# Other engine orders for the last four graphs of a four-layer graph network

**Profiler page.** How to read it: one execution, slowest core, us unless ns; L and a number is a source line. 1 busy time by engine, 2 the same in 40 slices (tenths; PEclk the granted TensorE clock), 3 DMA queues, 4 the chain that set the end, 5 groups by cost and what they waited for, 6 DMA issues and landing times.

```text
span 303.7 us, 6239 instructions; the slowest of 8 cores (299.9 to 303.8 us)
## 1 busy us (share of the span) xinstructions
PE 262.6 (86%) x1908; PEld 190.7 (63%) x1908; DVE 248.3 (82%) x774; ACT 209.4 (69%) x621; POOL 123.0 (40%) x222
## 2 busy tenths in 40 slices
PE   7457899999999999999969899998899999667840
PEld 7345677778787778777746565554666677445610
DVE  2785779879898898888889869998698997989871
ACT  2362787868868597578673746878787886687860
POOL 0015040130603405041083254446566656176885
PEclk9997999999999999999997999999999999999985
DMA  7989990000000000000021033343222122323411
GB/s 163 168 209 347 341 294 22 2 2 2 2 0 2 1 2 2 2 2 0 0 38 36 10 61 69 69 72 69 36 51 55 37 37 41 65 38 66 141 71 69
DMA packets 31169, 20.46 MB, mean 67 GB/s; under 512 B 26144, under 2 KB 27296, under 8 KB 30752
## 3 DMA queue, kind: packets, MB, share of 16 engines
q1 hardware_dynamic: 31136, 20.06, 27.2%
HBM read 11.67 MB, written 2.10 MB: 45 GB/s over the span
## 4 chain that ended last, share of the span: by engine, by line
PE 37%; DVE 23%; issue 10%; POOLq 7%; ACT 7%; POOL 6%; DMA 6%; SPq 2%; DVEq 0%; ACTq 0%
PE bank L86 19%; DVE a_prob L519 7%; DMA a_xt<-in_xt 6%; ACT a_prob L390 5%; PE bank L721 5%; POOLq L821 4%; POOL n_y L1369 3%; PE bank L694 3%; PE bank L683 2%; PE bank L707 2%; PE bank L1249 2%; DVE a_negmax L507 2%; PE bank L1255 2%; POOLq L816 2%; POOL n_shift L823 2%
## 5 line engine op out<-in xcount | busy, mean ns | idle before, releaser
L390 ACT ACTIVATE a_prob<-bank,a_negmax 128x128 f32<-128x128 f32 x128 | 45.0, 378 | 24.0 <-DVE a_negmax L507 24.0
L323 POOL TENSOR_TENSOR a_gate<-a_exp_adj,s_adj 128x256 f32<-128x256 f32 x8 | 6.3, 790 | 84.8 <-ACT a_exp_adj L384 64.4
L86 PE MATMUL bank<-a_xt_hi,a_w_hi 128*128 128x256 f16 x128 | 35.6, 278 | 4.6 <-DVE a_w_lo L564 3.9
L519 DVE SCALAR_TENSOR_TENSOR a_prob<-a_prob,a_weight,a_gate 128x128 f32<-128x128 f32 x128 | 38.5, 362 | 1.1
L86 PE MATMUL bank<-a_xt_lo,a_w_hi 128*128 128x256 f16 x128 | 35.5, 277 | 0.0
L86 PE MATMUL bank<-a_xt_hi,a_w_lo 128*128 128x256 f16 x128 | 35.4, 276 | 0.0
L721 PE MATMUL bank<-a_w_out,a_ctx_t 128*128 128x256 f32 x128 | 30.8, 383 | 0.0
L390 ACT ACTIVATION_READ_ACCUMULATOR a_prob<-bank,a_negmax 128x1 f32 x128 | 27.8, 217 | 0.0
L336 POOL TENSOR_TENSOR a_rstd<-a_veps,s_minus_half 128x1 f32<-128x1 f32 x16 | 9.6, 600 | 41.2 <-DVE a_veps L534 41.1
L721 PEld LDWEIGHTS bank<-a_w_out,a_ctx_t 128*128 128x128 f32 x128 | 23.5, 193 | 3.1
L829 ACT ACTIVATE s_x<-n_y,n_shift,n_rstd 128x256 f32<-128x256 f32 x39 | 23.0, 593 | 3.1 <-POOL n_shift L823 3.1
(11 more groups left out here) (193 smaller groups left out, 771.8 us busy)
## 6 DMA issues: line engine op xcount, KB each, us to landing
a_xt<-in_xt SPq DMA_DIRECT2D x8, 256.0 KB, 14.2
s_x<-in_x SPq DMA_DIRECT2D x2, 1024.0 KB, 16.8
result<-s_x SPq DMA_DIRECT2D x7, 256.0 KB, 2.1
a_w_raw<-in_w_qkv SPq DMA_DIRECT2D x3, 512.0 KB, 6.1
s_adj_t<-in_adj_t SPq DMA_DIRECT2D x1, 1024.0 KB, 19.3
s_adj<-in_adj SPq DMA_DIRECT2D x1, 896.0 KB, 20.8
a_w_out<-in_w_out SPq DMA_DIRECT2D x1, 512.0 KB, 19.3
b_w_in<-in_w SPq DMA_DIRECT2D x1, 512.0 KB, 18.6
```

The lines of the kernel that those rows point to most:

```text
L86: last = nc.tensor.matmul(dst, left[a][kt], right[b][kt], start=i == 0, stop=i == len(passes) - 1)
L390: last = nc.scalar.activation(self.prob[s][:, c, :], self.ps_score[s][:, c * N:(c + 1) * N], ACT.Exp, bias=self.negmax[s][:, c:c + 1], acc ...
L519: last = nc.vector.scalar_tensor_tensor(out=self.prob[s][:, c, :], in0=self.prob[s][:, c, :], scalar=self.weight[s][:, c:c + 1], in1=self. ...
```

**Timings so far.**

| | us |
|---|---|
| measured, median of 3 runs | 306.82 (305.57 to 307.44) |
| the profiled execution's own time | 305.81 |
| span of its slowest core, core 0 | 303.8 |
| spans of the 8 cores | 299.9 to 303.8 |
| busy: PE / DVE / ACT / POOL | 262.6 / 248.3 / 209.4 / 123.0 |
| mean granted clock of TensorE, core 0 | 0.956 of full speed |

**Computes.**

```python
def _L3_gnn_ref(hidden_state, adjacent_matrix, W, a):
    Wh = jnp.einsum('bsi,io->bso', hidden_state, W)
    Wh1 = Wh @ a[:OUT_F, :]
    Wh2 = Wh @ a[OUT_F:, :]
    e = jax.nn.leaky_relu(Wh1 + jnp.swapaxes(Wh2, 1, 2), negative_slope=0.2)
    attention = jnp.where(adjacent_matrix > 0.5, e, -9e15)
    attention = jax.nn.softmax(attention, axis=1)
    h_prime = jnp.einsum('bst,bto->bso', attention, Wh)
    return jax.nn.elu(h_prime)
...
x = _layernorm(x + _L0_gnn_ref(x, nodemask, adj, adj, ...), axis=-1)
x = _layernorm(x + _L1_gnn_ref(x, adj, L1_gnn_W), axis=-1)
x = _layernorm(x + _L2_gnn_ref(x, adj, ...), axis=-1)
x = _layernorm(x + _L3_gnn_ref(x, adj, L3_gnn_W, L3_gnn_a), axis=-1)
```

**Modification.** The slots from graph 15 on get an order of their own on ScalarE and VectorE. VectorE adds the halves of graphs 14 and 15 (GpSimd did), and in slot 15 it takes the reciprocal, the maximum and the scaled features ahead of the part above zero; in slot 16 the scaled features of graph 15 come first too. ScalarE writes the results of graphs 12 and 14 (GpSimd did), and in slot 15 it writes the result of graph 9 behind the attention exponential instead of ahead of the slope. GpSimd keeps the roots. TensorE makes three products of the identity with itself behind the attention product of graph 13 and three behind that of graph 14; nothing reads them. Stores stay in the same runs of graphs, with waits to match.

```diff
--- before.py
+++ after.py
@@ -1263,6 +1263,8 @@
     TAIL = 5
     SLOPE = 0.2
     NEG = -9000000000000000.0
+
+    ENDING = G - 4
     LOADS = 2
 
     def __init__(self, nc, mem, sh, feed, norm, layer0, before):
@@ -1303,10 +1305,11 @@
         for first, count in runs:
             if first == G - 1:
                 sp.wait_ge(self.norm.last_done, 1)
+            elif first >= self.ENDING:
+                sp.wait_ge(self.norm.ln_done, self.FIRST + self.ENDING // 2 + first + count - self.ENDING)
             else:
                 sp.wait_ge(self.even_done, first // 2 + 1)
-                if count == 2:
-                    sp.wait_ge(self.norm.ln_done, self.FIRST + first // 2 + 1)
+                sp.wait_ge(self.norm.ln_done, self.FIRST + first // 2 + 1)
             sp.dma_start(self.sh.dram["result"][:, first:first + count, :], self.sh.x[:, first:first + count, :]).then_inc(self.stored, 16)
         sp.wait_ge(self.stored, 16 * len(runs))
 
@@ -1346,77 +1349,127 @@
                 norm.root(pool, n - 4, 1, shifted=old < G - 1)
             elif old % 2 == 1:
                 norm.root(pool, n - 4, 2)
-            even = old if old == G - 2 else old - 1
-            if old < G - 1 and even % 2 == 0:
-                i = (self.FIRST + even) % Norm.DEPTH
-                pool.drain()
-                nc.gpsimd.tensor_scalar(self.sh.x[:, even, :], norm.y[i][:], norm.rstd[:, i:i + 1], norm.shift[:, i:i + 1], ALU.mult,
-                                        ALU.add).then_inc(self.even_done, 1)
-        if there(g - 2):
-            old = g - 2
-
-            pool.wait_ge(self.eh_done, old + 1)
-            if old < Norm.DEPTH:
-                norm.free(pool, n - 2)
-            elif old % 2 == 0:
-                pool.wait_ge(self.even_done, (old - Norm.DEPTH) // 2 + 1)
-            else:
-                pool.wait_ge(norm.ln_done, self.FIRST + (old - Norm.DEPTH) // 2 + 1)
-            if old == 0:
-
-                pool.wait_ge(norm.y_done, n - 2)
-            pool.wait_ge(self.pos_done, old + 1)
-            nc.gpsimd.tensor_tensor(norm.y[(n - 2) % Norm.DEPTH][:], self.e_h[old % 2], self.pos[old % 2], ALU.add).then_inc(norm.y_done, 1)
+                if old < self.ENDING:
+                    i = (n - 5) % Norm.DEPTH
+                    pool.drain()
+                    nc.gpsimd.tensor_scalar(self.sh.x[:, old - 1, :], norm.y[i][:], norm.rstd[:, i:i + 1], norm.shift[:, i:i + 1], ALU.mult,
+                                            ALU.add).then_inc(self.even_done, 1)
+        if there(g - 2) and g - 2 < G - 2:
+            self.add_halves(pool, nc.gpsimd, g - 2)
+
+    def add_halves(self, eng, ops, g):
+
+        n, norm = self.FIRST + g, self.norm
+        eng.wait_ge(self.eh_done, g + 1)
+        if g < Norm.DEPTH:
+            norm.free(eng, n)
+        elif g % 2 == 0:
+            eng.wait_ge(self.even_done, (g - Norm.DEPTH) // 2 + 1)
+        else:
+            eng.wait_ge(norm.ln_done, self.FIRST + (g - Norm.DEPTH) // 2 + 1)
+        if g == 0:
+            eng.wait_ge(norm.y_done, n)
+        eng.wait_ge(self.pos_done, g + 1)
+        ops.tensor_tensor(norm.y[n % Norm.DEPTH][:], self.e_h[g % 2], self.pos[g % 2], ALU.add).then_inc(norm.y_done, 1)
+
+    def slope(self, act, g):
+        act.wait_ge(self.s_turned, g + 1)
+
+        wait(act, self.e_done, g - 1)
+        self.nc.scalar.activation(self.leaky[g % 2][:], self.ps_s[g % 2][:, 0:N], ACT.Prelu, bias=self.s_col[g % 2][:, 1:2],
+                                  alpha=self.SLOPE).then_inc(self.leaky_done, 1)
+
+    def below_zero(self, act, g):
+        nc, p = self.nc, g % 2
+        act.wait_ge(self.pos_done, g + 1)
+        nc.scalar.activation(self.below[p], self.ps_h[p][:, 0:D], ACT.Relu, scale=-1.0).then_inc(self.below_done, 1)
+        act.wait_ge(self.below_done, g + 1)
+
+        wait(act, self.norm.y_done, self.FIRST + g - 1)
+        nc.scalar.activation(self.e_h[p], self.below[p], ACT.Exp, scale=-1.0).then_inc(self.eh_done, 1)
+
+    def attention(self, act, g):
+        act.wait_ge(self.max_done, g + 1)
+
+        wait(act, self.h_done, g - 1)
+        self.nc.scalar.activation(self.e_att[g % 2][:], self.leaky[g % 2][:], ACT.Exp, bias=self.negmax[g % 2][:],
+                                  accum_out=self.e_sum[g % 2][:]).then_inc(self.e_done, 1)
 
     def scalar(self, act, g):
-        nc, n, p = self.nc, self.FIRST + g, g % 2
-        if there(g - 6) and p == 1 and g - 6 < G - 1:
-            self.norm.result(act, n - 6)
-        if there(g) and p == 0:
+        n, result = self.FIRST + g, self.norm.result
+        if g == G - 1:
+            self.slope(act, g)
+            self.below_zero(act, g - 2)
+            self.attention(act, g)
+            result(act, n - 6)
+            return
+        if g > G - 1:
+            if there(g - 2):
+                self.below_zero(act, g - 2)
+            if g == G:
+                result(act, self.FIRST + self.ENDING - 1)
+            elif g == G + 2:
+                result(act, self.FIRST + self.ENDING)
+                result(act, self.FIRST + self.ENDING + 1)
+            elif g == G + 3:
+                result(act, self.FIRST + G - 2)
+            return
+        if there(g - 6) and g % 2 == 1:
+            result(act, n - 6)
+        if there(g) and g % 2 == 0:
             self.feed.copy_hi(act, n // 2 + 1)
         if there(g):
-            act.wait_ge(self.s_turned, g + 1)
-
-            wait(act, self.e_done, g - 1)
-            nc.scalar.activation(self.leaky[p][:], self.ps_s[p][:, 0:N], ACT.Prelu, bias=self.s_col[p][:, 1:2],
-                                 alpha=self.SLOPE).then_inc(self.leaky_done, 1)
+            self.slope(act, g)
         if there(g - 2):
-
-            act.wait_ge(self.pos_done, g - 1)
-            nc.scalar.activation(self.below[p], self.ps_h[p][:, 0:D], ACT.Relu, scale=-1.0).then_inc(self.below_done, 1)
-            act.wait_ge(self.below_done, g - 1)
-
-            wait(act, self.norm.y_done, n - 2 - 1)
-            nc.scalar.activation(self.e_h[p], self.below[p], ACT.Exp, scale=-1.0).then_inc(self.eh_done, 1)
+            self.below_zero(act, g - 2)
         if there(g):
-            act.wait_ge(self.max_done, g + 1)
-
-            wait(act, self.h_done, g - 1)
-            nc.scalar.activation(self.e_att[p][:], self.leaky[p][:], ACT.Exp, bias=self.negmax[p][:], accum_out=self.e_sum[p][:]).then_inc(self.e_done, 1)
+            self.attention(act, g)
+
+    def column(self, dve, g):
+        dve.wait_ge(self.w_done, g + 1)
+        self.nc.vector.tensor_scalar(self.s_col[g % 2][:], self.ps_w[g % 4][:, D:D + 2], self.w.scale[:, 1:2], None, ALU.mult).then_inc(self.s_done, 1)
+
+    def above_zero(self, dve, g):
+        dve.wait_ge(self.h_done, g + 1)
+
+        wait(dve, self.norm.y_done, self.FIRST + g - 1)
+        self.nc.vector.scalar_tensor_tensor(out=self.pos[g % 2], in0=self.ps_h[g % 2][:, 0:D], scalar=0.0, in1=self.sh.x[:, g, :],
+                                            op0=ALU.max, op1=ALU.add).then_inc(self.pos_done, 1)
+
+    def invert(self, dve, chain, g):
+        dve.wait_ge(self.e_done, g + 1)
+        return chain.mark(self.nc.vector.reciprocal(self.r_sum[:], self.e_sum[g % 2][:]))
+
+    def largest(self, dve, g):
+        dve.wait_ge(self.leaky_done, g + 1)
+        self.nc.vector.tensor_reduce(self.negmax[g % 2][:], self.leaky[g % 2][:], op=ALU.max, axis=AX.X, negate=True).then_inc(self.max_done, 1)
+
+    def share(self, dve, chain, g, inverse):
+        chain.settle(inverse)
+
+        wait(dve, self.h_done, g - 1)
+        self.nc.vector.tensor_scalar(self.wh[g % 2], self.ps_w[g % 4][:, 0:D], self.r_sum[:], self.w.scale[:, 0:1], ALU.mult,
+                                     ALU.mult).then_inc(self.wh_sb, 1)
+
+    def spread_of(self, dve, chain, g):
+        chain.settle(self.norm.statistics(dve, chain, self.FIRST + g))
+        self.norm.variance(self.FIRST + g)
 
     def vector(self, dve, chain, g):
         nc, n, p, norm, old = self.nc, self.FIRST + g, g % 2, self.norm, g - 1
+        if g >= G - 1:
+            self.vector_ending(dve, chain, g)
+            return
         if there(g + 1):
-            dve.wait_ge(self.w_done, g + 2)
-            nc.vector.tensor_scalar(self.s_col[1 - p][:], self.ps_w[(g + 1) % 4][:, D:D + 2], self.w.scale[:, 1:2], None, ALU.mult).then_inc(self.s_done, 1)
+            self.column(dve, g + 1)
         if there(g - 2):
-            dve.wait_ge(self.h_done, g - 1)
-
-            wait(dve, norm.y_done, n - 2 - 1)
-            nc.vector.scalar_tensor_tensor(out=self.pos[p], in0=self.ps_h[p][:, 0:D], scalar=0.0, in1=self.sh.x[:, g - 2, :],
-                                           op0=ALU.max, op1=ALU.add).then_inc(self.pos_done, 1)
+            self.above_zero(dve, g - 2)
         if there(old):
-            dve.wait_ge(self.e_done, old + 1)
-            inverse = chain.mark(nc.vector.reciprocal(self.r_sum[:], self.e_sum[old % 2][:]))
+            inverse = self.invert(dve, chain, old)
```

(41 more changed lines are left out.)

**Forecast.** GpSimd's queue was taken to bound the end of layer 3. Four tasks of about 0.75 us, 3.0 together, would not all come off: 306.8 less 2.5 gives 304.3 us, range 302.8 to 305.7.

**After the run.** Run time went down by 0.61%.

The changed kernel takes 304.77 us (median of 20 runs) against 306.83 us before (median of 20): ratio 0.9939, 95% interval 0.9915 to 0.9963. That is 1.9 us less (1.1 to 2.6). The medians take in all 20 runs and the ratio the fast ones alone, 16 of the 20 with the change, since in the other four one die or both ran at a lower clock and the time was 5% and more longer. The profiled execution's slowest core is core 5, with a span of 301.1 us; it was core 0, with 303.8 us.

A forecast was written before the change was run, and what follows sets the result against it.

The forecast's parts named there:

- The main cause: End of layer 3: GpSimd's queue bounds the kernel; taking two sums and two results off it brings the last result 2.5 us earlier.
- The size of the four tasks: GpSimd's queue at the end of layer 3: two sums and two results, about 0.75 us each with issue, 3.0 us together.
- Graph 13's statistics 0.2 us later, behind the scaled features of graph 15: VectorE's new order: these statistics, ended at 294.30 before, come 0.2 us later, so the pair's roots start from about 294.55.
- The part above zero of graph 13 0.9 us later: VectorE's new order: this part, which ScalarE needs before graph 15's exponential, comes later by about 0.9 us.
- The unread products worth nothing: TensorE's last products: they are to hold the clock, but GpSimd's roots of 12 to 14 are still busy; counted as nothing.

**Why the prediction was right, and where its sum was off.**

**The main cause: right.** The prediction said that GpSimd's queue ends the kernel, and that taking two sums and two results off it is what shortens the time. Times here are counted from a mark that the change doesn't touch, the start of VectorE's last d_s_col, the small scaling of graph 15's score columns, to VectorE's last result, which ends the computation. The kernel with these four moves alone, in the old order and without the unread products, had its last result 2.1 us earlier than the kernel before, on cores at either clock (10.69 instead of 12.82, 11.21 instead of 13.33), and took 0.9933 of its time. The whole change brings 1.84 us on the five cores whose clock had held and 2.35 on the three where it had fallen, and takes 0.9939 of the time. With the two sums alone put back on GpSimd 1.36 us of it was lost, with the two results alone put back 1.48 us. The clock is not the main cause: with the unread products alone added to the kernel before, which held the clock, the last result came at 12.82 us on all eight cores and the time was 0.9986 (0.9953 to 1.0019).

**The size of the four tasks: right as costs, not as gain.** They were put at 0.75 us each, 3.0 together, of which 0.5 was expected not to come off. Measured, the moves alone brought 2.1 of the 3.0: one of the tasks stood in a gap. In the kernel before, GpSimd's sum of graph 14 ran while VectorE still made graph 13's statistics, which the next roots need. On a core with its clock up these roots started 6.50 us after the mark with the sum in the queue and 6.44 without it. So 0.06 us of its 0.74 came back. The three other tasks gave 1.44 us (result of 12 and sum of 15) and 0.63 us (result of 14, about 0.74 less the 0.11 us by which n_veps of graph 14's root became longer), and 0.06, 1.44 and 0.63 make the 2.13 us that the moves alone measured. On the cores whose clock had fallen the split is another one: the sum of graph 14 had come late there, and without it the roots started at 6.55 instead of 7.02, but GpSimd then idled 0.41 us for graph 14's statistics, which wait for the slow product. The total is the same 2.1 us.

**Graph 13's statistics 0.2 us later, behind the scaled features of graph 15: wrong.** They ended 6.34 us after the mark (core 5 of the changed kernel) instead of 6.45 (core 0 of the kernel before, from which the forecast was read), and the roots started at 6.44 where 6.70 was forecast. VectorE had finished graph 15's scaled features 5.39 us after the mark, ahead of the sum of graph 13, which GpSimd ended at 5.66 and for which the statistics wait.

**The part above zero of graph 13 0.9 us later: nearly.** It moved from 2.27 to 2.96 us after the mark, 0.69 later, and graph 15's exponential moved with it (3.45 to 4.14). That harmed nothing. Before, on core 0, VectorE took the part above zero of graph 14 first and waited 0.76 us for a product at half the clock; now graph 15's scaled features don't stand behind it and start at 4.85 instead of 5.36.

**The unread products worth nothing: near enough in the changed kernel, not by themselves.** They hold the clock: the last product takes 0.70 us on all eight cores, and 1.22 on most without them. Added to the kernel before they brought all eight cores to the 12.82 us of the cores whose clock had held, where three had taken 13.33 when it fell ahead of graph 14's product. In the changed kernel graph 15's statistics end at 8.93 us and its root starts at 10.04, so 0.5 us on the product has room. With the products left out of it, the last result came 0.27 us earlier on most cores: the slower product makes VectorE's sums start later, 7.07 instead of 6.63 us after the mark for graph 14's on core 2, so that they fall beside other steps of GpSimd, and the pair's roots take 1.70 us instead of 2.10 on seven of eight cores. That is luck of timing: on the one core where they still took 1.96 us only 0.16 us came back. The products and the new order guard against the same half microsecond; with both in, neither has work left. The times of these two kernels, 0.9927 (0.9881 to 0.9973) and 0.9939 (0.9915 to 0.9963), don't tell them apart; the traces do.

**The step that the sum left out.** The roots' own duration was taken as unchanged. A root is three small steps of GpSimd, n_veps, n_rstd and n_shift. Those of the pair of graphs 12 and 13 took 1.71 us before and 2.10 in the changed kernel, and beside them VectorE now adds two on-chip tensors (the sums of graphs 14 and 15). With the sums back on GpSimd they took 1.71 us again, although VectorE's statistics of graph 14 ran beside them. The Trainium skill, page "SBUF — State Buffer", section "SBUF: two separate sides", says that a GpSimd operation that reads SBUF and a VectorE operation with two inputs from SBUF take turns at one pair of ports for a whole instruction, whichever starts first. The trace agrees for GpSimd as the second: n_rstd, started 0.14 us into VectorE's sum, took 0.83 us instead of 0.70, and the two n_shift beside VectorE's next sum 0.76 instead of 0.50. The loss of n_rstd, 0.13 us, is less than the 0.28 us that were left of the sum when it began.

**The total.** 304.3 us was forecast and 304.77 measured, 2.5 us of gain against 1.9 (1.1 to 2.6). The forecast was drawn from core 0, the slowest of its execution and one of three whose clock had fallen early. There the tail became 2.35 us shorter, 0.15 less than forecast: the pair's roots started 0.26 us earlier than forecast (6.44 instead of 6.70) and took 0.39 us longer (2.10 instead of 1.71). That these two misses nearly cancel is luck. On the five cores whose clock had held, the gain was only 1.84 us, since they had no half microsecond of slow product to win back, and the slowest core is not always one of the three. That the measured ratio lies nearer the second figure fits this, but its interval holds both.

**What to carry to other kernels.**

Before adding up the tasks that are taken off a full queue, look for one that fills a wait: on the chain it shows as busy time, and its removal turns it into idle time (0.74 us of work, 0.06 us of gain on the cores at the full clock). Work moved to another engine can slow what stays behind, so the operations left on the old engine are to be read again beside the new neighbour. And where two safeguards are added against the same loss, try each without the other: here, on the cores whose clock had fallen, the new order took 0.5 us off the tail of the moves alone (11.21 to 10.7) and the unread products 0.4 (to 10.83), and together they ended 0.15 to 0.27 us later than either alone on most cores (10.98).

**What was not expected of the hardware.**

- VectorE's sum of two on-chip tensors makes small GpSimd operations longer when these start during it or just ahead of it: n_rstd on 128 x 2 took 0.83 us instead of 0.70, n_veps 0.24 to 0.32 instead of 0.19, and the two n_shift, the first begun 0.05 us ahead of the sum, 0.76 instead of 0.50. n_rstd ended 0.55 us behind the sum in the changed kernel (294.55 to 295.10) and 0.56 with the old order of slots 15 and 16 (295.77 to 296.33), though it had begun 0.14 us into the sum in the one and 0.19 in the other. This is what a wait inside n_rstd for the sum's end would give; no row shows such a wait itself. The other way round there was next to nothing: with the unread products left out, VectorE's sum started 0.32 us into n_rstd (292.96 to 293.66) on core 2 and still took 0.41 us, and n_rstd 0.70. The longest of VectorE's sums took 0.46 us, and one that started 0.02 us into n_rstd took 0.45. By the Trainium skill, page "SBUF — State Buffer", section "SBUF: two separate sides", the sum would have had to wait for the instruction's end; here it didn't.
- Three unread products (six instructions, 0.83 us together) behind each of two products kept the granted clock at its upper level (2.4 GHz) through the next product on all eight cores of every kernel that had them. Without them graph 15's product took 1.22 us on 13 of 16 cores in the two kernels with the moves, and 0.98 to 1.11 on the other three.
